# One vector operation a batch row for a norm, token mixing ahead of single products, and new orders, in a decoder layer on eight cores

## What was changed

- A norm subtracts the mean and multiplies by the root in one DVE operation with two scalars (before: two operations, the first of which did not need the root). The functions `center_of` and the buffer `xc` go; what waited for the centred rows now waits for the normed ones.
- The mixed tokens are formed ahead of the products: Pool does it for the pairs 0 to 2 with five operations each, DVE for pair 3 with three. The key product is one of 256 columns a pair, the gate product one a batch row; ScalarE copies the turned weights out.
- The orders of all engines are new. Cross-attention products of pair 0 stand before the end of self attention. Eight more calls of `keep_warm` stand in the list (and one is shorter by one), most of them between the last products; the products of ones are 34 in place of 17.

```diff
             def mix_key(p, n):
...
-                nc.tensor.matmul(dst, wT[:, FK, :], xeT[p][:, :, 1:T + 1], start=True, stop=False)
-                nc.tensor.matmul(dst, wT[:, FK_LAST, :], xeT[p][:, :, 0:T], start=False, stop=True)\
+                nc.tensor.matmul(take(("fk", p), n)[:, 0:NT], wT[:, FK, :],
+                                 x_key[p % 2][:, :, :].rearrange("p b t -> p (b t)"), start=True, stop=True)\
...
             def mix_gate(p, n):
...
-                    nc.tensor.matmul(dst[:, D * b:D * b + D], xeT[p][:, b, 1:T + 1], wT[:, FR, :],
-                                     start=True, stop=False)
-                    last = nc.tensor.matmul(dst[:, D * b:D * b + D], xeT[p][:, b, 0:T], wT[:, FR_LAST, :],
-                                            start=False, stop=True)
+                    last = nc.tensor.matmul(dst[:, D * b:D * b + D], x_gate[p % 2][:, b, :], wT[:, FR, :],
+                                            start=True, stop=True)
...
+            def mix_x(p):                                   # Pool
...
+                nc.gpsimd.tensor_tensor(d, now, last, ALU.subtract).then_inc(x_stepped[p], 1)
...
+                for dst, c in ((x_key, MK), (x_gate, MR)):
+                    nc.gpsimd.tensor_scalar(dst[p % 2][:, :, :], d, cols[:, c:c + 1], 1.0, ALU.mult, ALU.mult)\
...
+                    nc.gpsimd.tensor_tensor(dst[p % 2][:, :, :], dst[p % 2][:, :, :], last, ALU.add)\
...
+            def mix_x(p):                                   # DVE
...
+                nc.vector.tensor_tensor(d, now, last, ALU.subtract).then_inc(x_stepped[p], 1)
...
+                    nc.vector.scalar_tensor_tensor(out=dst[p % 2][:, :, :], in0=d, scalar=cols[:, c:c + 1], in1=last,
+                                                  op0=ALU.mult, op1=ALU.add).then_inc(ready, 1)
...
-            def center_of(k, p):
...
-                    nc.vector.tensor_scalar(xc[p][:, b, :], src[:, b, :], moments[p][:, k, b, 0:1], None, ALU.subtract)\
...
             def norm_of(k, p):
...
-                    nc.vector.tensor_scalar(xn[p][:, b, :], xc[p][:, b, :], root[p][:, k, b:b + 1], None, ALU.mult)\
-                        .then_inc(ln_out[k], 1)
+                    nc.vector.tensor_scalar(xn[p][:, b, :], src[:, b, :], moments[p][:, k, b, 0:1],
+                                            root[p][:, k, b:b + 1], ALU.subtract, ALU.mult).then_inc(ln_out[k], 1)
```

The hand-over from self to cross attention in TensorE's order, cut:

```diff
-            scores(("E", 0, 3, 1, 2, 2), ("E", 0, 3, 1, 0, 1), ("E", 0, 3, 1, 3, 7), ("E", 0, 3, 1, 1, 5))
...
-            project_ck(0, 3)
...
-            turn_sums(0, 3, 3)
-            scores(("M", 1, 0, 0, 2, 1), ("M", 1, 0, 0, 0, 2), ("M", 1, 0, 0, 3, 7), ("M", 1, 0, 0, 1, 0))
+            project_ck(0, 6)
...
+            scores(("E", 0, 3, 1, 0, 0), ("E", 0, 3, 1, 2, 6), ("E", 0, 3, 1, 1, 5), ("E", 0, 3, 1, 3, 4))
+            scores(("M", 1, 0, 1, 0, 3), ("M", 1, 0, 1, 2, 2), ("M", 1, 0, 1, 1, 1), ("M", 1, 0, 1, 3, 7))
...
+            scores(("M", 1, 0, 0, 0, 3), ("M", 1, 0, 0, 2, 5), ("M", 1, 0, 0, 1, 2), ("M", 1, 0, 0, 3, 4))
...
+            turn_sums(0, 3, 3)
```

The last products, after:

```diff
+            mix_gate(0, 7)
+            turn_sums(1, 3, 4)
+            mix_key(0, 5)
+            turn_x(2, 1, 2)
+            keep_warm(1, 2)
+            turn_att(1, 3, 1)
+            mix_value(0, 6)
+            project_o(1, 3, 3)
+            turn_x(2, 2, 0)
+            keep_warm(7, 6)
+            mix_gate(1, 7)
+            mix_key(1, 5)
+            keep_warm(4, 2)
             turn_x(2, 3, 4)
+            mix_value(1, 2)
+            keep_warm(1, 6)
+            mix_key(2, 1)
             mix_gate(2, 6)
             mix_key(3, 3)
             mix_value(2, 0)
-            mix_gate(3, 2)
+            mix_gate(3, 7)
             mix_value(3, 5)
```

More of the change, by code:

```diff
@@ L50 @@
[L50 to L54, removed]
@@ L152, in decoder_layer @@
         w_raw = sb("w_raw", [P, 8, P])
-        wT = sb("wT", [P, 13, P])
-        (SQ, SK, SV, SO, CQ, CK, CV, CO, FR, FK, FV, FR_LAST, FK_LAST) = range(13)
+        wT = sb("wT", [P, 11, P])
+        (SQ, SK, SV, SO, CQ, CK, CV, CO, FR, FK, FV) = range(11)
         cols = sb("cols", [P, 5])
@@ L195, in decoder_layer @@
         attT = [sb(f"attT{n}", [P, PAIR, T]) for n in range(2)]
+        step = [sb(f"step{n}", [P, PAIR, T]) for n in range(2)]
+        x_key = [sb(f"x_key{n}", [P, PAIR, T]) for n in range(2)]
+        x_gate = [sb(f"x_gate{n}", [P, PAIR, T]) for n in range(2)]
         k_relu = [sb(f"k_relu{n}", [P, NT]) for n in range(2)]
@@ L225, in decoder_layer @@
         wq_scaled = sem("wq_scaled")
-        wc_turned, wc_ready, wf_turned, mu_put, wf_ready = [
-            sem(n) for n in ("wc_turned", "wc_ready", "wf_turned", "mu_put", "wf_ready")]
+        wc_turned, wc_ready, wf_turned, wf_ready = [
+            sem(n) for n in ("wc_turned", "wc_ready", "wf_turned", "wf_ready")]
         cbq_ready, cbv_widened, out_bias_mm, out_bias_ready = [
@@ L247, in decoder_layer @@
             sem(n) for n in ("o_made", "x1_ready", "x1_biased", "co_made", "x2_ready")]
+        x_scaled = sem("x_scaled")
+        x_stepped, x_key_ready, x_gate_ready = [
+            [sem(f"{n}{p}") for p in range(NP)] for n in ("x_stepped", "x_key_ready", "x_gate_ready")]
         fk_made, fr_made, relu_ready, tanh_ready, k_act_ready, fv_made, y_gated, y_ready = [
@@ L584, in mix_value @@
                     pe.wait_ge(k_act_ready, p + 1)
+                if new(wf_ready, 2):
+                    pe.wait_ge(wf_ready, 2)
                 project_tokens(take(("fv", p), n), k_act[p % 2], FV, T).then_inc(fv_made, 1)
@@ L642, in _ @@
             turn_x(0, 0, 2)
-            keep_warm(3, 4)
-            project_kq(0, 3)
-            turn_x(0, 1, 4)
+            keep_warm(3, 3)
+            turn_x(0, 1, 3)
+            project_kq(0, 4)
             project_v(0, 5)
-            turn_x(0, 2, 6)
-            turn_ctx(0, 7)
-            project_kq(1, 0)
-            turn_mask(1)
-            turn_ctx(1, 2)
-            project_v(1, 3)
-            turn_cross_weights(4)
-            scores(("M", 0, 0, 0, 2, 0), ("M", 0, 0, 1, 0, 7), ("M", 0, 0, 0, 3, 6), ("M", 0, 0, 1, 1, 1))
@@ new lines, in _ @@
+            turn_mask(0)
+            project_v(1, 1)
+            scores(("M", 0, 0, 0, 0, 2), ("M", 0, 0, 0, 2, 3), ("M", 0, 0, 0, 1, 4), ("M", 0, 0, 0, 3, 5))
+            keep_warm(0, 1)
+            scores(("M", 0, 0, 1, 0, 0), ("M", 0, 0, 1, 2, 6), ("M", 0, 0, 1, 1, 1), ("M", 0, 0, 1, 3, 7))
+            turn_x(0, 2, 2)
+            turn_x(0, 3, 3)
+            turn_ctx(0, 4)
+            project_kq(2, 2)
+            scores(("M", 0, 1, 0, 2, 5), ("M", 0, 1, 1, 0, 3), ("M", 0, 1, 0, 3, 0), ("M", 0, 1, 1, 1, 4))
@@ new lines, in _ @@
+            project_ck(0, 6)
+            project_kq(3, 1)
+            turn_max(0, 0, 2)
+            scores(("M", 0, 1, 1, 2, 7), ("M", 0, 1, 0, 0, 5), ("M", 0, 1, 1, 3, 6), ("M", 0, 1, 0, 1, 3))
+            keep_warm(0, 1)
+            scores(("E", 0, 0, 1, 2, 0), ("E", 0, 0, 1, 3, 1))
+            scores(("E", 0, 0, 1, 0, 2), ("E", 0, 0, 1, 1, 4))
+            scores(("E", 0, 0, 0, 0, 7), ("E", 0, 0, 0, 2, 5), ("E", 0, 0, 0, 1, 6), ("E", 0, 0, 0, 3, 0))
+            turn_max(0, 1, 3)
+            attend(0, 0, 1, 1, 1)
@@ new lines, in _ @@
+            attend(0, 0, 1, 0, 1)
+            scores(("M", 0, 2, 0, 0, 2), ("M", 0, 2, 0, 2, 4), ("M", 0, 2, 0, 1, 7), ("M", 0, 2, 0, 3, 3))
+            attend(0, 0, 0, 0, 1)
+            attend(0, 0, 0, 1, 1)
+            scores(("E", 0, 1, 1, 0, 5), ("E", 0, 1, 1, 2, 6), ("E", 0, 1, 1, 1, 0), ("E", 0, 1, 1, 3, 2))
+            scores(("M", 0, 2, 1, 0, 4), ("M", 0, 2, 1, 2, 7), ("M", 0, 2, 1, 1, 1), ("M", 0, 2, 1, 3, 3))
+            project_v(2, 5)
+            turn_sums(0, 0, 6)
+            attend(0, 1, 1, 0, 0)
@@ new lines, in _ @@
+            attend(0, 1, 1, 1, 0)
+            scores(("M", 0, 3, 0, 2, 4), ("M", 0, 3, 0, 3, 2))
+            turn_att(0, 0, 7)
+            scores(("M", 0, 3, 0, 0, 6), ("M", 0, 3, 0, 1, 1))
+            scores(("E", 0, 1, 0, 0, 5), ("E", 0, 1, 0, 2, 3), ("E", 0, 1, 0, 1, 7), ("E", 0, 1, 0, 3, 4))
+            turn_max(0, 2, 2)
+            project_o(0, 0, 6)
+            project_v(3, 1)
+            make_out_bias(5)
+            turn_ctx(1, 2)
+            scores(("E", 0, 2, 1, 2, 3), ("E", 0, 2, 1, 3, 6))
@@ new lines, in _ @@
+            attend(0, 1, 0, 0, 0)
+            attend(0, 1, 0, 1, 0)
+            scores(("E", 0, 2, 1, 0, 7), ("M", 0, 3, 1, 2, 4), ("E", 0, 2, 1, 1, 5), ("M", 0, 3, 1, 3, 2))
+            scores(("E", 0, 2, 0, 0, 3), ("E", 0, 2, 0, 2, 6), ("E", 0, 2, 0, 1, 1), ("E", 0, 2, 0, 3, 0))
+            scores(("M", 0, 3, 1, 0, 4), ("M", 0, 3, 1, 1, 7))
+            attend(0, 2, 1, 0, 2)
+            turn_sums(0, 1, 5)
+            attend(0, 2, 1, 1, 2)
+            attend(0, 2, 0, 1, 2)
+            turn_max(0, 3, 3)
@@ new lines, in _ @@
+            project_ck(1, 6)
+            turn_x(1, 0, 4)
+            turn_att(0, 1, 1)
```

(282 more changed lines are left out.)

436 lines of the change are left out of this document (132 added, 304 removed).

## What the kernel has to compute

```python
x = x + self_attention(layernorm(x))             # 16 heads of 8, window of 64 tokens back
x = x + cross_attention(layernorm(x), ctx, mask) # 77 context rows, masked, with biases
x = x + ffn(layernorm(x))

def layernorm(x): return (x - mean(x)) / sqrt(var(x) + eps)

def ffn(x, W_r, W_k, W_v, mu_r, mu_k):           # x is 128 tokens by 128 features a batch row
    x_prev = x shifted by one token, zeros first
    xr = mu_r * x + (1 - mu_r) * x_prev
    xk = mu_k * x + (1 - mu_k) * x_prev
    r = sigmoid(xr @ W_r.T)
    return r * (square(relu(xk @ W_k.T)) @ W_v.T)
```

## Where the time went without the edit

| | before |
|---|---|
| time, median of 3 | 124.05 us (123.75 to 124.67) |
| the profiled execution, its own time | 124.53 us |
| its span (slowest core, core 7) | 123.0 us |
| spans of the other seven cores | 115.6 to 116.4 us |
| busy on core 7: PE, DVE, ACT, POOL | 114.2, 78.8, 65.7, 42.8 us |
| chain that ended last, core 7 | PE 71%, DVE 16%, issue 8% |
| `keep_warm` products | 17, together 6.8 us busy |

### One profiled run, no edit

How to read it: one execution, slowest core, us unless ns; L and a number is a source line. 1 busy time by engine, 2 the same in 40 slices (tenths; PEclk the granted TensorE clock), 3 DMA queues, 4 the chain that set the end, 5 groups by cost and what they waited for, 6 DMA issues and landing times.

```text
span 123.0 us, 4930 instructions; the slowest of 8 cores (115.6 to 123.0 us)
## 1 busy us (share of the span) xinstructions
PE 114.2 (93%) x1877; PEld 70.1 (57%) x1877; DVE 78.8 (64%) x261; ACT 65.7 (53%) x142; POOL 42.8 (35%) x94
## 2 busy tenths in 40 slices
PE   4899999989899999999996999999999999998990
PEld 0248645445467577678574562444655456887880
DVE  5898999992945486186799874420255403888752
ACT  4949730148059459774343222575728889733430
POOL 4465699660000005036999940001400000334300
PEclk9999999999999999999999755555999999999999
DMA  2754020000000000000000000000000000000112
GB/s 63 181 103 100 12 79 12 5 5 5 5 0 5 8 0 5 5 0 5 0 5 0 3 0 0 3 5 0 0 5 0 0 5 0 0 5 0 45 43 85
DMA packets 5378, 2.48 MB, mean 20 GB/s; under 512 B 1144, under 2 KB 5356, under 8 KB 5356
## 3 DMA queue, kind: packets, MB, share of 16 engines
q1 hardware_dynamic: 5212, 2.11, 7.0%
q10 hardware_dynamic: 144, 0.07, 0.2%
HBM read 1.65 MB, written 0.53 MB: 18 GB/s over the span
## 4 chain that ended last, share of the span: by engine, by line
PE 71%; DVE 16%; issue 8%; ACT 1%; POOL 1%; DVEq 1%; ACTq 0%; POOLq 0%
PE bank L518 11%; PE bank L457 11%; DVE neg_max L1409 7%; PE bank L407 5%; PE bank L446 5%; PE bank L387 5%; PE bank L278 4%; PE bank L306 4%; PE bank L283 3%; PE bank L465 2%; PE bank L532 2%; PE bank L431 2%; PE bank L552 2%; PE bank L379 2%; DVE stats L1354 2%
## 5 line engine op out<-in xcount | busy, mean ns | idle before, releaser
L1409 DVE TENSOR_REDUCE neg_max<-bank 128x4 f32<-128x384 f32 (+1 forms) x64 | 29.0, 511 | 11.3 <-PE bank L407 8.0
L1057 ACT ACTIVATE probs<-bank,mask_cols 77x512 f32<-77x512 f32 x32 | 19.7, 681 | 11.8 <-PE bank L465 11.8
L1052 ACT ACTIVATE probs<-bank 128x512 f32<-128x512 f32 x32 | 16.4, 615 | 8.8 <-PE bank L446 8.8
L902 POOL TENSOR_SCALAR spreads<-moments 128x2 f32<-128x2 f32 x12 | 3.1, 258 | 45.7 <-DVE moments L1358 45.6
L518 PE MATMUL bank<-probs,v_heads 128*32 128x128 f32 (+1 forms) x512 | 18.5, 285 | 0.0
L518 PEld LDWEIGHTS bank<-probs,v_heads 128*32 128x32 f32 (+1 forms) x512 | 13.9, 113 | 4.3 <-issue 3.8
L457 PE MATMUL bank<-kq_heads,ck 32*77 32x512 f32 x64 | 15.2, 804 | 0.5 <-ACT probs L1057 0.5
L875 POOL TENSOR_SCALAR kq_heads<-kq,head_mask 128x256 f32<-128x256 f32 x24 | 12.1, 524 | 3.2 <-ACT kq L985 3.2
L893 POOL TENSOR_SCALAR kq_heads<-kq,head_mask 128x256 f32<-128x256 f32 x16 | 7.4, 482 | 13.7 <-ACT kq L1017 13.6
L1434 DVE TENSOR_TENSOR shift<-bank,max_mask 128x512 bf16<-128x512 f32 x8 | 5.5, 687 | 9.7 <-PE bank L502 9.7
L387 PE MATMUL bank<-kq_heads,kq 32*32 32x384 f32 (+2 forms) x256 | 10.7, 406 | 0.2 <-issue 0.2
(11 more groups left out here) (121 smaller groups left out, 198.0 us busy)
## 6 DMA issues: line engine op xcount, KB each, us to landing
x<-x SPq DMA_DIRECT2D x4, 128.0 KB, 3.4
y<-x SPq DMA_DIRECT2D x4, 128.0 KB, 1.8
ctx<-ctx SPq DMA_DIRECT2D x4, 77.0 KB
w_raw<-L_attn_Wq ACTq DMA_DIRECT2D x1, 64.0 KB, 2.6
wT<-L_attn_Wk SPq DMA_DIRECT2D x1, 64.0 KB, 3.3
wT<-L_attn_Wv SPq DMA_DIRECT2D x1, 64.0 KB, 3.4
w_raw<-L_xattn_Wq SPq DMA_DIRECT2D x1, 64.0 KB, 2.7
w_raw<-L_xattn_Wk SPq DMA_DIRECT2D x1, 64.0 KB, 3.1
```

The costliest lines, as they stand in the source:

```text
L1052: nc.scalar.activation(dst[:, b, r, :], src[:, :], ACT.Exp).then_inc(exp_done, 1)
L1057: nc.scalar.activation(dst[0:TC, b, r, :], src[0:TC, :], ACT.Exp, bias=mask_cols[:, c:c + 1])\
L1409: nc.vector.tensor_reduce(neg_max[:, unit_no[s, p], r, b, :], bank_of["max", s, p, b, r][:, 0:I * keys].rearrange("p (i k) -> p i k", i=I) ...
```

## Forecast, written ahead of the run

It took TensorE to bound the kernel, on the one core whose clock falls (7.4 us); 115.6 - 1.2 - 2 + 1.5 + 1.5 = 115.4 us of span, plus 1.5 us, gave 117.0 us, range 113.5 to 123.8.

## On the chip

Change in run time: -3.1%.

| | before | after |
|---|---|---|
| time, median of 4 | 124.2 us (123.75 to 124.67) | 120.52 us (119.84 to 120.56) |
| profiled execution, its own time | 124.53 us | 120.53 us |
| its span, slowest core | 123.0 us (core 7) | 118.8 us (core 3) |
| spans of the other cores | 115.6 to 116.4 us | 117.2 to 118.6 us |
| lowest mean clock of a core | 0.931 | 0.997 |

The changed kernel takes 0.969 of the time before (95% interval 0.963 to 0.976): 3.7 us less. The four executions of the kernel before in this ratio took 123.75 us and more, like the profiled one, in which one core's clock fell; in three of fourteen later executions of it no core's clock fell, and these took 117.86, 117.93 and 118.03 us, less than the changed kernel.

The account below looks back on a forecast made before the run.

Parts of the forecast that it names:

- The main cause: Hand-over from self to cross attention: core 7's clock falls to half after TensorE's wait; the fall goes in most executions, minus 7.4 us.
- the new order: End of self attention mixed with first cross products: TensorE should wait less there, so the clock fall goes in most executions.
- DVE's loss of the centring: DVE's norms: the centring goes, claimed to be mostly off the path, with no time of its own in the sum.
- The sum for the undisturbed rest: Whole span without a clock fall: 115.6 - 1.2 - 2 + 1.5 + 1.5 = 115.4 us.
- The start, 115.6 us: Span the sum starts from: core 6's 115.6 us at the full clock.
- The wait of 1.2 us, counted as saved: Hand-over to cross attention: TensorE's wait for DVE's maxima before the first bias product should go, minus 1.2 us.
- The products taken out, counted as 2 us saved: Second key product and half of the gate products go, 2.4 + 3.1 us busy with overlapping ends; 2 us counted.
- The mixing, charged 1.5 us with its three DVE operations: Pool's mixing, 3.1 us a pair, hidden for most pairs; with pair 3's three DVE operations charged 1.5 us.
- The products of ones, charged 1.5 us: Fillers on TensorE that are in the way, charged 1.5 us.

## Looking back

### Why the prediction was right on the direction and 3.5 us too low

**The main cause was predicted and is shown.** The prediction said that the time before was that of one core whose clock falls to half after TensorE's wait of 1.2 us for DVE's maxima at the hand-over from self to cross attention, and that the new order takes the fall away. The fall is gone: in four executions of the changed kernel no core's mean clock was under 0.995. That the fall hangs on this wait was shown from both sides. The kernel before with four products of ones in that wait took 117.96 us in place of 124.25; with the norm alone as one DVE operation, which shortens the wait to 0.3 us, it took 117.52 us; with that norm and six useless DVE copies that bring the wait back to 1.4 us it took 130.72 us, with falls in all four executions. Filling the wait did not end the falls altogether: in one of five executions two cores fell. And a wait of this length does not bring the fall by itself. In the profiled execution of the kernel before it came on core 7; on core 6 with the same wait of 1.2 us, and on cores 0 and 3 with 1.4 us, it did not, and in 3 of 14 later executions it hit no core. In the changed kernel TensorE waits 1.1 to 1.2 us for one bank between 14 and 24 us on seven of eight cores, and none falls. What makes the difference is open.

**What takes the fall away was credited to the wrong part.** The prediction put it down to the new order, and called DVE's loss of the centring mostly off the path. But in DVE's order at the hand-over the centring of the last pair (xc) stands right ahead of the maxima that TensorE waited for, as the timeline of DVE on core 7 of the kernel before shows (start, length, instruction):

```profile
65.20 0.25 DVE L1358 BATCH_NORM_AGGREGATE moments<-stats 128x2 f32<-128x6 f32 x2
65.56 0.83 DVE L1365 TENSOR_SCALAR xc<-x,moments 128x128 f32<-128x128 f32 x2
66.30 0.85 DVE L1409 TENSOR_REDUCE neg_max<-bank 128x4 f32<-128x308 f32 x2
```

So 0.83 us of centring lay on the path. With the norm alone, in the old orders, the wait was 0.3 us and no core fell. The norm is enough; whether the new order would do it by itself was not tried.

The Trainium skill, in "TensorE: Matmul & The Clock Gate", "Part 1: The HAM clock gate", says that half rate is the default and that activity releases it, and that this gate knows two ratios only; the traces agree, with a clock of 0.50 from 70 to 85 us on core 7 of the kernel before and of 1.00 ahead of its fall. The same section says that the gate's sampling runs on its own and is not started by the kernel. That could make it chance which core is hit; no run here shows that.

**The sum for the undisturbed rest was wrong.** It started from 115.6 us, took off 3.2 us and added 3.0 us, for 115.4 us of span. The slowest span of the changed kernel is 118.8 us, 3.4 us more, and even the kernel before without a fall takes 117.9 us of time. Step by step:

- The start, 115.6 us: this was the fastest core's span. The time is the slowest core's, and undisturbed cores of the kernel before reach 116.4 us in the same execution. That is 0.8 us.
- The wait of 1.2 us, counted as saved: with the norm alone, which takes most of the wait away, the undisturbed cores gain about 0.5 us (0.6 us between the slowest of them, 116.4 and 115.8 us).
- The products taken out, counted as 2 us saved: in the new order this brought nothing that can be seen. From the end of the last products that sum the attention to the end of the last value product, the kernel before with the new norm takes 13.3 us on its slowest core; the changed kernel without the mixing, which has the single products, takes 14.0 us. In the new order the end is held by the chain of statistics, root, norm and transpose of the pairs, with TensorE waiting in it (0.9 us for the last pair's norm in that run), not by the number of products. In the old order, with the new norm, it is otherwise: there the chain that ended last runs from product to product, and the second key product (L564) and the second gate products (L577) hold about 3.1 us of it from 98 us on. A part of that chain on core 0 (start, length, instruction):

```profile
106.48 0.22 PE bank L575 x2
106.70 0.22 PE bank L577 x2
106.93 0.22 PE bank L575 x2
107.15 0.22 PE bank L577 x2
107.38 0.46 PE bank L563 x2
107.83 0.43 PE bank L564 x2
```

So the 2 us were a plausible price in the old order, but the new one moved the path to other engines. Single products in the old order were not tried.
- The mixing, charged 1.5 us with its three DVE operations: 1.1 us measured, by leaving it out (119.38 us against 120.52). That term was about right.
- The products of ones, charged 1.5 us: they cost nothing that taking them out gives back. Without them the clock falls in the last 12 us on most cores and the time is 121.21 us.
- The new order of self attention, not in the sum at all. In the changed kernel the transposes of pairs 2 and 3 stand behind the first scores and wait for banks whose maxima DVE has yet to take. The stretch from 16 to 24 us on its slowest core, where TensorE is busy for 6.03 of 8 us:

```profile
16.00:24.00 8.00, 6.03 (x134) 3.61 (x130) 7.79 (x18) 2.65 (x6) 6.07 (x15) 1.00 0.13 37
```

The same stretch on the slowest core of the kernel before with the new norm alone, where it is busy for 8.00 of 8 us:

```profile
16.00:24.00 8.00, 8.00 (x187) 4.24 (x193) 7.76 (x19) 1.58 (x3) 6.22 (x15) 1.00 0.11 31
```

From 24 to 32 us it is the other way, 7.73 against 7.03 us, so over the sixteen microseconds TensorE is busy 1.3 us less. The waits of TensorE on that core of the changed kernel, from 14 to 24 us, name what it waits for:

```profile
PE bank L287 <- DVE neg_max L1427: 1.2, 1, 1.2
PE bank L383 <- DVE neg_max L1427: 0.6, 1, 0.6
```

Added up, an estimate: 0.8 us of the start, 0.6 us of the wait, 2 us of the products and 1.9 us of the new orders (next paragraph), less 0.4 us charged too much for the mixing and 1.5 us for the products of ones, make the 3.4 us by which the span was missed.

**Where the rest of the gain went.** The norm alone, in the old orders, took 117.52 us; the whole change took 120.52 us. On the slowest cores of the two profiled executions these 3.0 us (115.8 to 118.8 us of span) divide so: the last product that sums the attention ends at 99.2 us in the one and 100.4 us in the other, 1.2 us later; from there to the last value product it is 13.3 and 15.1 us, 1.8 us more, of which the mixing is 1.1 us (14.0 us without it) and 0.7 us are left, by subtraction, to the order of the end. The other cores agree: over all eight the last of these products ends at 98.5 and 99.6 us on average, and the rest takes 13.3 and 15.1 us on each. The first 1.2 us are put down to the new orders by subtraction, since the changed kernel without the mixing reaches that point no sooner on its slowest core (100.5 us; 99.3 us on average), and by the waits above; which of the moved calls makes them was not tried. The slowest core also got its second pair of x later than others (its statistics began at 6.95 us, on core 6 at 5.82 us). That cannot be the main of it: on core 2 they began at 5.72 us, and the last product that sums the attention still ended at 100.2 us.

So the change is faster only because the kernel before lost 6.3 us to a clock that fell behind a wait. One part of it, the norm in one operation, is enough to take the fall away and gains 6.7 us alone; the other parts give back 3.0 us of it.

### What to carry to other kernels

Where one core of eight is longer than the rest, read its granted clock in stretches first, and the wait of TensorE just ahead of the fall: putting a wait of 1.4 us back here cost 13 us. Such a wait was cured here at its own place, by a shorter chain on the engine that it waits for, or, in four of five executions, by products of ones; the new order of everything brought new waits. And sum from the slowest undisturbed core, not from the fastest, and do not count busy time as saved in a stage whose end hangs on a chain of other engines.

### What the runs showed of the hardware that was not expected

The length of a wait does not decide which cores fall. In the profiled execution of the kernel before one core fell after a wait of 1.2 us, and two with waits of 1.4 us did not; with the new norm and a wait of 1.4 us put back, all eight fell, and the time went from 124 to 131 us. Many falls come in sizes: cores that fell ended some 4 us later (mean clock 0.957 or 0.958), 7 us later (0.93) or 13 us later (0.88). Others lie between, such as the 0.937 and 0.941 of the kernel before with its wait filled. And a DVE norm with two scalars takes 377 ns on average on 128x128 elements, where the two operations that it replaces took 304 and 287 ns.
